# Graph layers in four stages: ScalarE's edge loads moved behind its copies in the last stage, and 56 instead of 48 units scattered in the first

## The chip, the cores and the metric

One core of a Trainium2 chip. The metric is the time of one execution on the device in microseconds, as the median of 3 runs; the profile is of one further execution.

## The reference

Two graph layers on 100,000 nodes of width 64 and 50,000 edges sorted by destination:

```python
h = relu(layernorm(x))
x = x + L0(h)      # GATv2 attention on the edges (4 heads, softmax over the edges of a node),
                   # batch norm, relu(x @ W1 + b1) @ W2 + b2, batch norm
h = relu(layernorm(x))
proj = h @ W_kernel + W_bias
hh, Q, K, V = split(proj, 4)
eta = sigmoid(Q[dst] + K[src] + edge_attr_64 @ We_kernel + We_bias)
x = x + hh + segment_sum(eta * V[src], dst)
```

All is float32. Most nodes have no incoming edge.

## The kernel before

Edges are worked in 98 units (EU) of 512, nodes in 98 tiles (NT) of 1024 rows, each in software pipelines: in step t an engine does the part with lag k of unit t - k, and rings of 2 or 4 buffers lie between the parts. The first stage gathers the ends of the edges, computes the attention for each unit, and stores its rows in o_rows; for the first EARLY units GpSimd scatters the rows into z_rows while the stage still runs, and the stage ends with a barrier behind the last of these scatters. A short second stage derives the batch norm. The third stage runs the feed-forward net over 49 pairs of edge units and then over the 98 node tiles; the remaining EU - EARLY units are scattered by GpSimd at its start, and the first node tile is loaded from z_rows only when all of them have landed. The last stage writes all node rows, then does the edges backwards, while GpSimd first gathers y_rows, and then scatters the edges' rows over the output.

In an edge step of the last stage, TensorE does the output products of unit t - 7 (L1532, L1534), the V, K and Q products of unit t - 5 (L1543 to L1546) and the flips of unit t - 4 into one pair of PSUM banks (L1556, L1557). ScalarE issues the loads of units t and t - 3, copies HS (which the V product reads), W and Oe, and then does the gate and the norm.

Of the kernel before, what the change touches and what calls it, by code (L numbers as in the profile page):

```python
# [26 lines left out]
ACT = mybir.ActivationFunctionType  # L27
# [3 lines left out]
D = 64  # L31
# [3 lines left out]
GROUPS = 4  # L35
UNIT = P * GROUPS
RING = 4
EARLY_UNITS = 48
FAR = float(1 << 22)
EPS = 1e-5  # L40
NEG_SLOPE = 0.2
# [41 lines left out]
def await_unit(eng, sem, turn, lag, per=1):  # L83

    eng.wait_ge(sem, (turn.unit(lag) + 1) * per)


def await_free(eng, sem, turn, lag, ring=RING, per=1):

    if turn.r is None and turn.base - lag < ring:  # L90
        return
    eng.wait_ge(sem, (turn.unit(lag) + (1 - ring)) * per)
# [7 lines left out]
def await_slot_free(eng, sems, turn, lag, per=16):  # L100

    if turn.r is None and turn.base - lag < RING:
        return
    eng.wait_ge(sems[turn.slot(lag)], turn.lap(lag) * per)
# [7 lines left out]
def build(nc, a, out):  # L112
# [4 lines left out]
    EU = EP // UNIT  # L117
# [23 lines left out]
    with ExitStack() as top:  # L141
# [30 lines left out]
        with ExitStack() as c:  # L172
# [21 lines left out]
            n_, e_ = Rows("nodes"), Rows("edges")  # L194
# [52 lines left out]
            pT, pS, pB, pA = ps[0:2], ps[2], ps[3:5], ps[5]  # L247
# [14 lines left out]
            scattered = sems(c, "scattered")  # L262
# [804 lines left out]
        with ExitStack() as c:  # L1067
# [59 lines left out]
            pS, pD = ps[0], ps[1]  # L1127
# [138 lines left out]
            @block.scalar  # L1266
            def _(eng):
                Wk = a["L1_gnn_W_kernel"]
                wb = a["L1_gnn_W_bias"].rearrange("(o d) -> o d", o=1)
                wc = a["L1_gnn_W_bias"].rearrange("(k d o) -> k d o", k=4, o=1)  # L1270
                eng.wait_ge(w_zeroed, 5)
                for dst, src in ((whh[0:D, 0], Wk[:, 0:D]), (whh[D:P, 1], Wk[:, 0:D]),
                                 (wke[0:D, :], Wk[:, 2 * D:3 * D]), (wke[D:P, :], a["L1_gnn_We_kernel"]),
                                 (wq[0:D, :], Wk[:, D:2 * D]), (wv[0:D, :], Wk[:, 3 * D:4 * D]),
                                 (wo[0:D, :], Wk[:, 0:D]), (wag[0:D, :], a["ident"][0:D, 0:D]),
                                 (wag[D:D + 1, :], wb[:, 0:D])):
                    eng.dma_start(dst, src).then_inc(w_loaded, 16)
                for j in range(ROWS):
                    eng.dma_start(bh[0:1, j, :], wb[:, 0:D]).then_inc(w_loaded, 16)
                for i, src in enumerate((wc[1], wc[2], a["L1_gnn_We_bias"].rearrange("(d o) -> d o", o=1), wc[3])):  # L1280
                    eng.dma_start(bq[:, i:i + 1], src).then_inc(w_loaded, 16)

                eng.wait_ge(var_ready, 1)
                eng.activation(st[:, 7], st[:, 3], ACT.Ln, bias=epsc[0:1, :]).then_inc(fold_rstd_ready, 1)
                eng.wait_ge(fold_rstd_ready, 1)
                eng.activation(st[:, 8], st[:, 7], ACT.Exp, scale=-0.5).then_inc(fold_rstd_ready, 1)

                def nodes(t):
                    if t.has(0, NT):
                        await_free(eng, n_.v2_ready, t, 0)  # L1290
                        for dst, src in ((n_.X, a["x"]), (n_.Y, y_rows)):
                            eng.dma_start(dst[:, t.slot()].rearrange("p j d -> p (j d)"),
                                          tiles(src)[t.unit()]).then_inc(n_.loaded[t.slot()], 16)
                    if t.has(4, NT):
                        await_unit(eng, turned, t, 4)
                        await_free(eng, proj_ready, t, 4)
                        eng.activation(HT[:, t.slot(4)], pT[t.slot(4, 2)][:, :], ACT.Copy).then_inc(ht_ready, 1)  # L1297
                    if t.has(3, NT):
                        deviation(eng, t, n_)
                    if t.has(2, NT):  # L1300
                        square(eng, t, n_)
                    if t.has(7, NT):
                        await_unit(eng, on_ready, t, 7)
                        eng.dma_start(tiles(out)[t.unit(7)], On[:, t.slot(7)]).then_inc(rows_stored[t.slot(7)], 16)

                def edges(t):
                    if t.has(0, EU):
                        i, s = t.unit(), t.slot()
                        u = EU - 1 - i
                        await_slot(eng, spilled, t, 0)  # L1310
                        await_free(eng, e_.v2_ready, t, 0)
                        eng.dma_start(e_.X[:, s].rearrange("p j d -> p (j d)"), x_ends[u]).then_inc(e_.loaded[s], 16)
                        eng.dma_start(e_.Y[:, s, 0:GROUPS].rearrange("p j d -> p (j d)"), ys_rows[i]
                                      ).then_inc(e_.loaded[s], 16)
                        eng.dma_start(e_.Y[:, s, GROUPS:ROWS].rearrange("p j d -> p (j d)"), yd_rows[u]
                                      ).then_inc(e_.loaded[s], 16)
                    if t.has(3, EU):
                        s = t.slot(3)
                        await_free(eng, ag_ready, t, 3)
                        await_free(eng, edge_ready, t, 3)  # L1320
                        eng.dma_start(sm[:, s],
                                      same_d.rearrange("(u o e) -> u o e", o=1, e=UNIT)[t.unit(3)]
                                      .to_broadcast([P, UNIT])).then_inc(side_loaded[s], 16)
                        eng.dma_start(HS[D:P, s],
                                      a["edge_feats"].rearrange("f (u e) -> u f e", e=UNIT)[t.unit(3)]
                                      ).then_inc(side_loaded[s], 16)
                    if t.has(5, EU):
                        await_unit(eng, edge_turned, t, 5)
                        await_free(eng, edge_ready, t, 5)
                        eng.activation(HS[0:D, t.slot(5)], pS[0:D, :], ACT.Copy).then_inc(hs_ready, 1)  # L1330
                    if t.has(4, EU):
                        s, s2 = t.slot(4), t.slot(4, 2)
                        u = EU - 1 - t.unit(4)
                        await_unit(eng, e_.xf_ready, t, 4)
                        await_free(eng, edge_turned, t, 4, 2)
                        for g in range(GROUPS):
                            mm = eng.activation(W[:, s2, GROUPS + g, 1], e_.xf[:, s, GROUPS + g], ACT.Copy,
                                                scale=live[:, u, 1, g:g + 1])
                        mm.then_inc(x2_ready, 1)
                    if t.has(7, EU):  # L1340
                        await_unit(eng, out_ready, t, 7)
                        await_slot_free(eng, scattered, t, 7, 16 * GROUPS)
                        eng.activation(Oe[:, t.slot(7)].rearrange("p g d -> p (g d)"),  # L1343
                                       pO[t.slot(7, 2)][:, 0:GROUPS * D], ACT.Copy).then_inc(oe_ready, 1)
                    if t.has(5, EU):
                        s2 = t.slot(5, 2)
                        await_unit(eng, edge_ready, t, 5)
                        await_free(eng, softplus_ready, t, 5, 2)
                        eng.activation(EX[:, s2], pE[s2][0:D, :], ACT.Exp,  # L1349
                                       bias=bt[:, 2:3], scale=-1.0).then_inc(ex_ready, 1)  # L1350
                        await_unit(eng, ex_ready, t, 5)
                        await_free(eng, gate_ready, t, 5, 2)
                        eng.activation(SP[:, s2], EX[:, s2], ACT.Ln, bias=ones[0:D, 0:1]
                                       ).then_inc(softplus_ready, 1)
                        await_unit(eng, softplus_ready, t, 5)
                        await_free(eng, ms_ready, t, 5, 2)
                        eng.activation(GT[:, s2], SP[:, s2], ACT.Exp, scale=-1.0).then_inc(gate_ready, 1)
                    if t.has(2, EU):
                        square(eng, t, e_)
                    if t.has(3, EU):  # L1360
                        deviation(eng, t, e_)

                eng.wait_ge(bt_ready, 3)
                eng.wait_ge(w_zeroed, ZEROED)
                pipeline(eng, NT, DEPTH, nodes)
                eng.wait_ge(live_ready, 3)
                unrolled_edges(edges)
# [265 lines left out]
```

## Time and profile before

| | |
|---|---|
| time, median of 3 | 3781.54 us (3777.65 to 3784.18) |
| the profiled execution: its time, its span | 3773.53 us, 3771.7 us |
| busy share of the span | TensorE 84%, VectorE 82%, GpSimd 60%, ScalarE 49% |
| granted TensorE clock, mean of 400 to 1400 us, and of 1600 to 1700 us | 1.00, 1.00 |
| the same in each 100 us of 2900 to 3700 us | 0.88 to 0.91 |
| busy in 2900 to 3700 us (82 edge steps) | TensorE 693.8 us, VectorE 603.9 us, ScalarE 390.0 us |
| early scatters, L417 | 192, mean 1208 ns, 64.9 us idle between them |
| late scatters, L904 | 200, mean 972 ns, 63.9 us idle between them |
| TensorE's longest wait for the load of z_rows, 1680 to 1840 us | 31.2 us |
| scatters over the output, L1259 | 392, from 2863.5 us |

Times are from the start of the span. The granted clock is a share of TensorE's full speed. "Idle" is the time for which an engine waited just ahead of an instruction, put down to the event that came last before it went on. Matmuls are pipelined, and their ends are modelled.

### The profile page before, as it was taken

The numbers are of one execution on the slowest core, as the hardware profiler recorded it, in microseconds if no ns is written. First come the engines' busy times: TensorE is split into PE (matmuls) and PEld (weight loads), VectorE is DVE, ScalarE is ACT, GpSimd is POOL, SyncE is SP. The second block draws the span as 40 slices with busy tenths as digits, with TensorE's granted clock in tenths as the row PEclk, the third lists the DMA queues.
The fourth block names the chain that finished last, engine by engine and source line by source line (L and its number), as shares of the span: only waits on it lengthen the run. The fifth ranks groups of instructions, "written<-read, shape, count | busy, mean of one in ns | idle before, by whom it ended". The sixth has DMA issues, their size and how long they took to land. (4 is left out here: it accounts for less than half of the span.)

```text
span 3771.7 us, 55606 instructions
## 1 busy us (share of the span) xinstructions
PE 3157.1 (84%) x14530; PEld 1576.3 (42%) x14530; DVE 3078.2 (82%) x4798; ACT 1854.6 (49%) x3876; POOL 2248.5 (60%) x1964
## 2 busy tenths in 40 slices
PE   5768999999999997996999975666766888888887
PEld 0013444444444444442444433444433444444444
DVE  8988999999999997663655659999975777777776
ACT  5655665555655553442555542333333444444444
POOL 6777777777777774774000008888877444444444
PEclk9999999999999998998999997888787888998888
DMA  7872222222223222542333336666653333333332
GB/s 229 248 237 77 79 75 78 78 76 78 76 77 78 73 71 81 169 131 83 109 111 108 111 98 188 201 201 201 200 163 99 108 105 103 109 105 103 105 103 65
DMA packets 364530, 451.91 MB, mean 120 GB/s; under 512 B 97655, under 2 KB 199270, under 8 KB 364374
## 3 DMA queue, kind: packets, MB, share of 16 engines
q10 hardware_dynamic: 178946, 258.12, 21.8%
q1 hardware_dynamic: 122708, 133.04, 11.3%
q0 software_dynamic: 62720, 58.88, 7.2%
q8 instruction: 72, 1.18, 0.1%
q14 instruction: 84, 0.69, 0.1%
HBM read 287.27 MB, written 167.99 MB: 121 GB/s over the span
## 5 line engine op out<-in xcount | busy, mean ns | idle before, releaser
L407 POOL DMA_INDIRECT Gr<-in_x,gidx x784 | 905.8, 1155 | 253.6 <-issue 224.5
L1248 POOL DMA_INDIRECT Gr<-y_rows,gidx x392 | 492.0, 1255 | 614.1 <-DMA gidx<-in_src_groups 494.9
L1259 POOL DMA_INDIRECT out_rows<-Oe,sidx x392 | 424.1, 1082 | 476.2 <-ACT Oe L1343 383.9
L941 ACT ACTIVATE R<-ps,b1c 128x512 f32<-128x512 f32 x294 | 202.9, 690 | 348.1 <-PE ps L1052 332.1
L1450 DVE TENSOR_TENSOR_SCAN HD<-sm,HD,ps 128x512 f32<-128x512 f32 x97 | 124.1, 1279 | 234.8 <-PE ps L1557 234.8
L1052 PE MATMUL ps<-XT,w 64*128 64x512 f32 x1176 | 293.9, 618 | 0.0
L1041 PE MATMUL ps<-R,w 128*64 128x512 f32 x1176 | 286.5, 608 | 1.1 <-ACT R L941 0.7
L990 DVE TENSOR_SCALAR R<-ps,b1c 128x512 f32<-128x512 f32 x294 | 220.5, 750 | 81.4 <-PE ps L1052 76.2
L463 PE MATMUL ps<-B,sel 128*128 128x512 f32 x392 | 195.0, 620 | 105.4 <-DVE B L738 105.4
L555 ACT ACTIVATE HT<-ps 128x512 f32<-128x512 f32 x98 | 58.5, 597 | 436.6 <-PE ps L473 434.5
L1543 PE MATMUL ps<-HS,wv 128*64 128x512 f32 x196 | 148.8, 852 | 145.7 <-ACT HS L1330 145.7
L417 POOL DMA_INDIRECT z_rows<-Os,oidx x192 | 232.0, 1208 | 64.9 <-issue 58.3
L904 POOL DMA_INDIRECT z_rows<-late,late_idx x200 | 194.4, 972 | 106.0 <-issue 63.9
L650 DVE TENSOR_TENSOR_SCAN GM<-ps,GM,PR 128x512 f32<-128x512 f32 x194 | 245.4, 1265 | 0.0
L498 PE MATMUL ps<-HT,wlr 128*128 128x512 f32 x392 | 196.2, 623 | 5.4 <-ACT HH L557 5.3
L1510 PE MATMUL ps<-bh,ones 128*128 128x512 f32 x196 | 140.4, 805 | 70.6 <-ACT HT_s L1297 70.6
L1349 ACT ACTIVATE EX<-ps,bt 64x512 f32<-64x512 f32 x98 | 66.9, 682 | 257.8 <-PE ps L1546 257.8
L1557 PE MATMUL ps<-flip,W_s 128*128 128x128 f32 x784 | 192.7, 328 | 0.0
L483 PE MATMUL ps<-wfq,GM 128*128 128x64 f32 x1568 | 187.0, 273 | 3.2 <-DVE GM L650 3.2
L483 PEld LDWEIGHTS ps<-wfq,GM 128*128 128x128 f32 x1568 | 184.0, 193 | 4.9 <-DVE GM L650 3.3
L1297 ACT ACTIVATE HT_s<-ps 128x512 f32<-128x512 f32 x98 | 58.5, 597 | 257.5 <-PE ps L1521 257.5
L505 PE MATMUL ps<-LK,att_relu 128*4 128x512 f32 x392 | 184.2, 592 | 0.0
(200 smaller groups left out, 7681.1 us busy)
## 6 DMA issues: line engine op xcount, KB each, us to landing
X_nodes<-in_x ACTq DMA_DIRECT2D x196, 256.0 KB, 3.0
X_edges<-x_ends ACTq DMA_DIRECT2D x196, 256.0 KB, 2.7
z_rows<-hn ACTq DMA_DIRECT2D x98, 256.0 KB, 2.1
x_ends<-Gr SPq DMA_DIRECT2D x98, 256.0 KB
Zt<-z_rows SPq DMA_DIRECT2D x98, 256.0 KB
y_rows<-Y SPq DMA_DIRECT2D x98, 256.0 KB
Y_nodes<-y_rows ACTq DMA_DIRECT2D x98, 256.0 KB, 3.2
out_rows<-On ACTq DMA_DIRECT2D x98, 256.0 KB
```

Source lines behind the costliest of these rows:

```text
L407: eng.indirect_dma_start(out=Gr[:, t.slot(), 2 * g + side, :], out_offset=None, in_=a["x"], in_offset=bass.IndirectOffsetOnAxis(ap=gidx[:, ...
L417: eng.indirect_dma_start(out=z_rows, out_offset=bass.IndirectOffsetOnAxis(ap=oidx[:, t.slot(), g:g + 1], axis=0), in_=Os[:, t.slot(), g, : ...
L463: eng.matmul(pB[k][:, :], sel[:, k, :], B[:, t.slot(6, 2)], start=True, stop=True).then_inc(share_spread, 1)
L483: mm = eng.matmul(pA[:, g * D:g * D + D], GM[:, t.slot(7), k, g * P:g * P + P], wfq[:, k, :], start=(k == 0), stop=(k == 1))
L498: eng.matmul(pT[k][:, :], wlr[:, k * P:k * P + P], HT[:, t.slot(4, 2)], start=True, stop=True).then_inc(pre_ready, 1)
L650: eng.tensor_tensor_scan(GM[:, s, k], pB[k][:, :], PR[:, t.slot(6, 2), k], 0.0 if t.first(6) else GM[:, (s - 1) % RING, k, UNIT - 1:UNIT], ...
L941: eng.activation(R[:, t.slot(1, 2), 0, k], pH[2 * k][:, :], ACT.Relu, bias=b1c[:, k:k + 1]).then_inc(relu_a, 1)
L990: eng.tensor_scalar(R[:, t.slot(1, 2), 1, k], pH[2 * k + 1][:, :], b1c[:, k:k + 1], 0.0, ALU.add, ALU.max).then_inc(relu_v, 1)
L1041: mm = eng.matmul(o[q * D:q * D + D, :], w2[:, k, :], R[:, t.slot(2, 2), q, k], start=(k == 0), stop=(k == 1))
L1052: eng.matmul(pH[2 * k + q][:, :], w1[q * D:q * D + D, k * P:k * P + P], XT[q * D:q * D + D, t.slot(1)], start=True, stop=True).then_inc(hi ...
L1248: eng.indirect_dma_start(out=Gr[:, i % RING, g, :], out_offset=None, in_=y_rows, in_offset=bass.IndirectOffsetOnAxis(ap=gidx[:, EU - 1 - i ...
L1259: eng.indirect_dma_start(out=out, out_offset=bass.IndirectOffsetOnAxis(ap=sidx[:, i, g:g + 1], axis=0), in_=Oe[:, i % RING, g, :], in_offs ...
```

## The change

EARLY_UNITS goes from 48 to 56, so GpSimd scatters 32 more groups of 128 rows in the first stage and 32 fewer (168 for 200) in the third. In the last stage's edge step ScalarE issues its five loads (X, two of Y, sm, HS's lower half) behind the copies of HS, W and Oe instead of ahead of them. All waits stay with their instructions.

```diff
-EARLY_UNITS = 48
+EARLY_UNITS = 56
...
                 def edges(t):
+                    if t.has(5, EU):
+                        await_unit(eng, edge_turned, t, 5)
+                        await_free(eng, edge_ready, t, 5)
+                        eng.activation(HS[0:D, t.slot(5)], pS[0:D, :], ACT.Copy).then_inc(hs_ready, 1)
+                    if t.has(4, EU):
+                        ...
+                        for g in range(GROUPS):
+                            mm = eng.activation(W[:, s2, GROUPS + g, 1], e_.xf[:, s, GROUPS + g], ACT.Copy,
+                                                scale=live[:, u, 1, g:g + 1])
+                        mm.then_inc(x2_ready, 1)
+                    if t.has(7, EU):
+                        await_unit(eng, out_ready, t, 7)
+                        await_slot_free(eng, scattered, t, 7, 16 * GROUPS)
+                        eng.activation(Oe[:, t.slot(7)].rearrange("p g d -> p (g d)"),
+                                       pO[t.slot(7, 2)][:, 0:GROUPS * D], ACT.Copy).then_inc(oe_ready, 1)
                     if t.has(0, EU):
                         i, s = t.unit(), t.slot()
                         u = EU - 1 - i
                         await_slot(eng, spilled, t, 0)
                         await_free(eng, e_.v2_ready, t, 0)
                         eng.dma_start(e_.X[:, s].rearrange("p j d -> p (j d)"), x_ends[u]).then_inc(e_.loaded[s], 16)
                         ...
                         eng.dma_start(HS[D:P, s],
                                       a["edge_feats"].rearrange("f (u e) -> u f e", e=UNIT)[t.unit(3)]
                                       ).then_inc(side_loaded[s], 16)
-                    if t.has(5, EU):
-                        await_unit(eng, edge_turned, t, 5)
-                        ...
-                    if t.has(4, EU):
-                        ...
-                    if t.has(7, EU):
-                        ...
```

The minus lines are the three blocks that the plus lines put ahead of the loads.

## Rows read from the trace of the kernel before

**Rows 1.** Groups by line, 2900 to 3700 us: count | busy, mean | idle, releaser.

```profile
L1543 PE MATMUL ps<-HS,wv 128*64 128x512 f32 x163 | 123.3, 848 | 106.2 <-ACT HS L1330 106.2
```

**Rows 2.** Timeline, one edge step: start us, us, engine line [idle before <-releaser].

```profile
3306.20 0.59 ACT L1330 ACTIVATE HS<-ps 64x512 f32<-64x512 f32 x1 [2.27 <-DVE v_edges L1180]
...
3309.66 0.68 ACT L1349 ACTIVATE EX<-ps,bt 64x512 f32<-64x512 f32 x1 [1.66 <-PE ps L1546]
...
3312.51 0.21 ACT L1225 ACTIVATE rstd_edges<-lnv_edges 128x8 f32<-128x8 f32 x1
...
3314.99 0.59 ACT L1330 ACTIVATE HS<-ps 64x512 f32<-64x512 f32 x1 [2.28 <-DVE v_edges L1180]
```

**Rows 3.** Timelines: last early scatter, next stage's first VectorE work, first load of z_rows.

```profile
1455.53 1.20 POOL L417 DMA_INDIRECT z_rows<-Os,oidx  x1 [0.30 <-issue]
...
1485.37 0.68 DVE L760 TENSOR_REDUCE st<-ps 1x64 f32<-1x512 f32 x1 [2.76 <-PEq L158]
...
1758.38 0.34 SPq L871 DMA_DIRECT2D Zt<-z_rows  x1
```

More of the change, by code:

```diff
@@ L1306, in edges @@
                 def edges(t):
+                    if t.has(5, EU):
[3 more added lines that the diff above has]
+                    if t.has(4, EU):
+                        s, s2 = t.slot(4), t.slot(4, 2)
+                        u = EU - 1 - t.unit(4)
+                        await_unit(eng, e_.xf_ready, t, 4)
+                        await_free(eng, edge_turned, t, 4, 2)
+                        for g in range(GROUPS):
[7 more added lines that the diff above has]
+                                       pO[t.slot(7, 2)][:, 0:GROUPS * D], ACT.Copy).then_inc(oe_ready, 1)
                     if t.has(0, EU):
@@ L1326, in edges @@
                                       ).then_inc(side_loaded[s], 16)
-                    if t.has(5, EU):
-                        await_unit(eng, edge_turned, t, 5)
-                        await_free(eng, edge_ready, t, 5)
-                        eng.activation(HS[0:D, t.slot(5)], pS[0:D, :], ACT.Copy).then_inc(hs_ready, 1)
-                    if t.has(4, EU):
[L1332 to L1339, printed above, removed]
-                    if t.has(7, EU):
[L1341 to L1344, printed above, removed]
                     if t.has(5, EU):
```

## The prediction

> In the last stage the edge steps run as a loop between TensorE and ScalarE. TensorE stands still once a step, before the V product, until ScalarE has copied HS: 106.2 us in the 82 steps between 2900 and 3700 us, 1.3 us a step [rows 1]. The copy is not late for its data. ScalarE ends rstd at 3312.72 and starts the HS copy at 3314.99, and the 2.27 us between hold only the five edge loads that it issues [rows 2]. They have no wait that ends last: the data were spilled, and the slots freed, long before.
>
> With the loads behind the copies, HS is ready while TensorE still does the output products of the step, so the 1.3 us go. The loads then fall mostly into the 1.66 us in which ScalarE waits ahead of EX [rows 2], and EX hardly moves. A step at full clock takes 8.79 us (HS to HS, rows 2) and should take about 7.5; VectorE, with 604 us busy in 82 steps, 7.4 us each, lies just under that. The mean step is 9.7 us now, because the granted clock is about 0.89; where TensorE was this closely busy (400 to 1400 and 1600 to 1700 us) it was 1.00, so I expect the clock to rise as well. The scatters, and with them the end, start only after the gathers, at 2863 us, so about 93 steps gain: 120 us if the clock stays, 93 x (9.7 - 7.6) = 195 us if it is full; likeliest 175.
>
> First stage: 32 more scatters of 1.5 us, the last few 1.28, run on from 1456.7 us to about 1502 and land about 1504, while the stage now ends at about 1485: 19 us more [rows 3]. Later 32 x 1.28 = 41 us fewer precede the load of z_rows at 1758.38 [rows 3], for which TensorE waits 31.2 us; this wait goes, with some slow clock after it. Net gain about 14 us.
>
> The strongest way to a slower kernel is that the five issues delay EX by more than its idle time, so that ScalarE sets the step and it grows by 0.6 us, with the 19 us of the first stage on top: 3840 us.
>
> I predict 3592 us, range 3565 to 3655. Chances: faster 0.97, same 0.01, slower 0.02.

## The result, and the profile after

The changed kernel takes 3559.4 us (median of 4, 3559.0 to 3560.3) against 3779.6 us before on the same chip: ratio 0.9417, 95% interval 0.9400 to 0.9433, or 220 us less. Its profiled execution took 3559.70 us (span 3557.9 us), against 3773.53 us (span 3771.7 us) before; the traces therefore have 213.8 us to explain.

Windows of the changed kernel in the last stage: the length of each, then for each engine the busy time (x instructions), then the granted clock, the DMA share and GB/s.

```profile
core 0: us, PE busy (x) PEld busy (x) DVE busy (x) ACT busy (x) POOL busy (x), PEclk, DMA share, GB/s
...
2900.00:3000.00 100.00, 100.00 (x513) 61.41 (x513) 99.63 (x149) 64.14 (x162) 59.88 (x58) 1.00 0.46 137
3000.00:3100.00 100.00, 99.94 (x510) 61.05 (x508) 99.51 (x149) 64.55 (x160) 55.17 (x55) 1.00 0.47 141
3100.00:3200.00 100.00, 99.77 (x516) 61.73 (x515) 99.29 (x148) 64.69 (x165) 53.07 (x54) 1.00 0.46 135
```

TensorE and VectorE are both full, and the clock is 1.00 where it was 0.88 to 0.91. The group that answers to [rows 1], between 2950 and 3450 us:

```profile
L1543 PE MATMUL ps<-HS,wv 128*64 128x512 f32 x134 | 71.8, 618 | 0.4 <-ACT HS L1310 0.2
```

The idle time ahead of the V product has gone (0.4 us in 67 steps, where it was 106.2 us in 82), and a pass of it takes 618 ns instead of 848. In the kernel before, the five loads filled the time from the end of rstd (3312.72) to the HS copy (3314.99); the queue of ScalarE there:

```profile
3312.57 0.34 ACTq L1312 DMA_DIRECT2D X_edges<-x_ends  x1
3312.94 0.46 ACTq L1313 DMA_DIRECT2D Y_edges<-ys_rows  x1
3313.42 0.45 ACTq L1315 DMA_DIRECT2D Y_edges<-yd_rows  x1
3313.97 0.42 ACTq L1321 DMA_DIRECT2D sm<-same_d  x1
3314.42 0.47 ACTq L1324 DMA_DIRECT2D HS<-in_edge_feats  x1
```

and TensorE there, from the last of the output products to the V product:

```profile
3313.95 0.39 PE L1534 MATMUL ps<-wag,AG 128*128 128x64 f32 x2
3315.64 1.42 PE L1543 MATMUL ps<-HS,wv 128*64 128x512 f32 x2 [1.30 <-ACT HS L1330]
```

The timeline of ScalarE in one step of the changed kernel, which answers to [rows 2]:

```profile
3204.93 0.59 ACT L1310 ACTIVATE HS<-ps 64x512 f32<-64x512 f32 x1
3205.42 1.05 ACT L1317 ACTIVATE W_s<-xf_edges,live 128x64 f32<-128x64 f32 x4
3206.66 0.38 ACT L1323 ACTIVATE Oe<-ps 128x256 f32<-128x256 f32 x1 [0.19 <-PE ps L1534]
3206.72 0.34 ACTq L1330 DMA_DIRECT2D X_edges<-x_ends  x1
3207.09 0.46 ACTq L1331 DMA_DIRECT2D Y_edges<-ys_rows  x1
3207.58 0.45 ACTq L1333 DMA_DIRECT2D Y_edges<-yd_rows  x1
3208.12 0.39 ACTq L1339 DMA_DIRECT2D sm<-same_d  x1
3208.55 0.48 ACTq L1342 DMA_DIRECT2D HS<-in_edge_feats  x1
3209.38 0.68 ACT L1349 ACTIVATE EX<-ps,bt 64x512 f32<-64x512 f32 x1 [2.34 <-PE ps L1546]
...
3212.22 0.21 ACT L1225 ACTIVATE rstd_edges<-lnv_edges 128x8 f32<-128x8 f32 x1
3212.36 0.59 ACT L1310 ACTIVATE HS<-ps 64x512 f32<-64x512 f32 x1
```

The profile puts the copy's wait of 2.27 us before the change down to VectorE's L1180. With the copy ahead of the loads no wait is left before it, so it was the issues that held it. The HS copy now starts where rstd ends, the issues lie in ScalarE's wait for the Q product (over by 3209.03, EX at 3209.38), and the step is 7.43 us from HS to HS. At the end of the first stage and the first load of z_rows, answering to [rows 3]:

```profile
1498.56 0.97 POOL L417 DMA_INDIRECT z_rows<-Os,oidx  x1 [0.30 <-issue]
...
1503.70 0.68 DVE L760 TENSOR_REDUCE st<-ps 1x64 f32<-1x512 f32 x1 [21.30 <-PEq L158]
```

```profile
1740.44 0.67 SPq L871 DMA_DIRECT2D Zt<-z_rows  x1
```

The first stage ends 18.3 us later (1503.70 for 1485.37), but the load of z_rows goes out 17.9 us earlier, and no wait of TensorE for it is left. These marks put the whole difference in place; they are starts of the groups L760 (it works once behind the first stage and once behind the third) and L1259:

| | before | after | change |
|---|---|---|---|
| first work after the first stage | 1485.4 | 1503.7 | +18.3 |
| first work after the third stage | 2250.2 | 2234.2 | -16.0 in all, so the second and third stages gave 34.3 |
| first scatter over the output | 2863.5 | 2850.3 | -13.2 in all |
| first to last scatter over the output | 899.1 | 698.4 | -200.7 |

So 200.7 of the 213.8 us come from the phase in which the edge steps run beside the output's scatters.

### The profile page after: what moved, and what is told of

It reads as the page before. It is cut to its first block and busy times, and to the rows that moved or that the text cites. A ratio compares the mean times of both kernels' runs of the same rounds, so it can differ in the third digit from the quotient of the medians.

```text
span 3557.9 us, 55680 instructions
## 1 busy us (share of the span) xinstructions
PE 3052.7 (86%) x14530; PEld 1551.9 (44%) x14530; DVE 3078.1 (87%) x4798; ACT 1856.9 (52%) x3876; POOL 2230.8 (63%) x1964
## 5 line engine op out<-in xcount | busy, mean ns | idle before, releaser
L1259 POOL DMA_INDIRECT out_rows<-Oe,sidx x392 | 401.1, 1023 | 298.5 <-ACT Oe L1323 204.2
L417 POOL DMA_INDIRECT z_rows<-Os,oidx x224 | 265.1, 1183 | 74.8 <-issue 66.9
L904 POOL DMA_INDIRECT z_rows<-late,late_idx x168 | 163.7, 974 | 71.6 <-issue 53.7
L1052 PEld LDWEIGHTS ps<-XT,w 64*128 64x128 f32 x1176 | 101.7, 187 | 188.6 <-issue 188.6
L1556 PE MATMUL ps<-flip,W_s 128*64 128x128 f32 x784 | 165.7, 293 | 16.3 <-DVE W_s L1469 16.3
```

The costliest lines, as they stand in the source:

```text
L417: eng.indirect_dma_start(out=z_rows, out_offset=bass.IndirectOffsetOnAxis(ap=oidx[:, t.slot(), g:g + 1], axis=0), in_=Os[:, t.slot(), g, : ...
L1052: eng.matmul(pH[2 * k + q][:, :], w1[q * D:q * D + D, k * P:k * P + P], XT[q * D:q * D + D, t.slot(1)], start=True, stop=True).then_inc(hi ...
L1259: eng.indirect_dma_start(out=out, out_offset=bass.IndirectOffsetOnAxis(ap=sidx[:, i, g:g + 1], axis=0), in_=Oe[:, i % RING, g, :], in_offs ...
```

## The experiments

All ran in 3 rounds beside the kernel before. The first four shared a chip (before: 3780.5 us), the fifth ran on another (before: 3779.4 us).

### 56 early units alone

```diff
-EARLY_UNITS = 48
+EARLY_UNITS = 56
```

> The kernel before with 56 early units alone; the edge loads stay ahead of the copies. In the two traces the changed kernel ends its first stage 18.3 us later and starts its last stage 16.0 us earlier, so if the two halves of the change are independent this run takes 3780 - 16 = about 3764 us, and its edge steps keep their 9.55 us and a granted clock near 0.90. The rival, that the early units also speed up the last stage (fewer scatters in flight, another start of the gathers), gives a time clearly under 3755 us and steps shorter than 9.5 us.

Measured: 3766.4 us, ratio 0.9965 (0.9953 to 0.9978), 14.1 us less. The first stage ends at 1504.1 us and the third at 2236.0 us, as in the changed kernel. The edge steps are those of before: clock 0.85 to 0.91, and 906.1 us from the first to the last scatter over the output (899.1 before; executions of the kernel before differ by up to 15 us). The early units give 14 us, and no gain of the last stage is theirs.

### The loads behind the copies alone

```diff
-EARLY_UNITS = 56
+EARLY_UNITS = 48
```

(against the changed kernel)

> The kernel before with ScalarE's five edge loads behind the three copies, and still 48 early units. If the loads alone make the last stage shorter: 3559 + 16 = about 3576 us, first stage and stall for z_rows as before, edge steps of 7.43 us, TensorE about 100% busy at a granted clock of 1.00. If the early units have a part in it, over 3590 us.

Measured: 3576.9 us, ratio 0.9460 (0.9444 to 0.9476), 203.7 us less. TensorE waits 32.1 us for z_rows as before, the clock is 1.00 in every 100 us from 2900 to 3500 us, and the scatters over the output take 699.3 us. The two halves add up: 14.1 + 203.7 = 217.8 of 220.2 us.

### The idle time filled with work

The kernel before, with four matmuls whose result nobody reads, ahead of the output products in each edge step:

```diff
+FILL = 4
...
                         o = pO[t.slot(7, 2)]
+                        for q in range(FILL):
+                            eng.matmul(o[:, 2 * P:3 * P], ident[:, :], ones[:, :], start=True, stop=True)
                         for g in range(GROUPS):
```

> The kernel before (loads ahead of the copies, 48 early units) with four matmuls of 128x128 whose result nobody reads put ahead of the output products of each edge step, 1.4 us of TensorE work at full clock; everything else waits as before. It splits the gain of a step (9.55 to 7.40 us) into the idle time and the clock. Theory one: the clock of the last stage is low because TensorE stands still 1.3 us in each step. Then the filler takes the place of the idle time, the granted clock of 2900 to 3700 us rises from 0.90 to about 1.00, the step goes to 8.8 to 8.9 us, and the kernel takes 3780 - 93 x 0.7 = about 3715 us. Theory two: the clock is low for another reason (the matmuls of this stage, their operands, the loads running beside them), and rises in the changed kernel for that reason. Then the clock stays near 0.90, nothing is won, and the filler, longer at the lower clock, may add up to 1 us a step: 3780 to 3870 us.

Measured: 3702.1 us, ratio 0.9792 (0.9775 to 0.9808), 78.4 us less with more work done. The windows of this kernel:

```profile
2900.00:3000.00 100.00, 95.07 (x517) 61.14 (x517) 84.52 (x127) 54.25 (x138) 53.19 (x50) 1.00 0.40 121
3000.00:3100.00 100.00, 95.56 (x523) 61.88 (x522) 83.64 (x124) 54.96 (x137) 50.67 (x47) 1.00 0.37 114
```

and its HS copies, with the V product between them:

```profile
3200.03 0.59 ACT L1331 ACTIVATE HS<-ps 64x512 f32<-64x512 f32 x1 [2.27 <-DVE v_edges L1181]
...
3200.67 1.07 PE L1546 MATMUL ps<-HS,wv 128*64 128x512 f32 x2 [0.39 <-ACT HS L1331]
...
3208.83 0.59 ACT L1331 ACTIVATE HS<-ps 64x512 f32<-64x512 f32 x1 [2.28 <-DVE v_edges L1181]
```

The HS copy comes as late as before, yet the step shown is 8.80 us. Over 93 steps the mean is 8.73 us in place of 9.55 (Oe copies from 2874.54 to 3686.42, and in the kernel before 888.5 us from 2869.65 to 3758.1). TensorE's 1.3 us of idle time are down to 0.4, and the clock went to 1.00 with them, in all windows from 2900 to 3600 us. So the low clock of the stage came from the idle time, and not from its operations or loads, all of which are still there. It was 13 us faster than expected: the filler took about 0.9 us and not 1.4, less than the idle time, and so added nothing to the step.

Not every idle time of about 1 us does this. In the first stage of the kernel before, 400 to 1400 us, TensorE waits too:

```profile
L463 PE MATMUL ps<-B,sel 128*128 128x512 f32 x330 | 162.8, 615 | 88.2 <-DVE B L738 88.2
```

The 88.2 us are 83 waits of 1.06 us, one in every 12.0 us, and the clock stayed at 1.00. Whether the length of a wait or how often it comes makes the difference, no run here separates.

How the low clock looked in the kernel before, in 2 us windows of one slow step:

```profile
3324.00:3326.00 2.00, 0.84 (x8) 0.70 (x7) 2.00 (x5) 0.52 (x2) 0.00 (x0) 1.00 0.68 226
3326.00:3328.00 2.00, 1.88 (x3) 0.65 (x4) 2.00 (x4) 1.29 (x6) 0.43 (x1) 0.62 0.68 208
3328.00:3330.00 2.00, 2.00 (x3) 0.46 (x2) 2.00 (x4) 0.00 (x0) 1.70 (x2) 0.53 0.11 37
3330.00:3332.00 2.00, 2.00 (x11) 1.10 (x9) 0.55 (x1) 1.32 (x2) 1.39 (x3) 1.00 0.04 14
```

TensorE is busy 0.84 of the first 2 us, the clock then falls to near half (1.2 of 2.4 GHz) while the V, K and Q products run, and comes back. Such a step takes 10.46 us (here HS copies at 3325.48 and 3335.94), one without it 8.79 us [rows 2]. The mixture of the two is 9.8 us between 2900 and 3700 us; the 9.55 also hold the shorter steps at the end. By the Trainium skill, TensorE: Matmul & The Clock Gate, section "A second HAM failure mode: psum-queue depth-cycling", brief idle times between groups of matmuls set the clock swinging between its two levels in another kernel, a bf16 one; this trace and this run agree (0.90 with 1.3 us of idle time in a step, 1.00 with 0.4 us).

### Only the HS copy ahead of the loads

```diff
                         eng.activation(HS[0:D, t.slot(5)], pS[0:D, :], ACT.Copy).then_inc(hs_ready, 1)
-                    if t.has(4, EU):
-                        ...
-                    if t.has(7, EU):
-                        ...
                     if t.has(0, EU):
                         ...
                     if t.has(3, EU):
                         ...
+                    if t.has(4, EU):
+                        ...
+                    if t.has(7, EU):
+                        ...
                     if t.has(5, EU):
                         s2 = t.slot(5, 2)
```

(against the changed kernel)

> The changed kernel with only the copy of HS ahead of the five loads; the copies of W and Oe are behind them again. If what the change removed is the delay of the V product, which reads HS, this is as fast as the changed kernel: the W copy then ends about 4 us after the flips of the step before, and the flips that read it start about 4.9 us after them, so 3559 us, give or take 6. If the earlier copies of W and Oe (the flips' operand and the scatters' data) carry part of the gain, the time goes up by a share of the 200 us: over 3580 us.

Measured: 3558.6 us, ratio 0.9416 (0.9400 to 0.9432), the same as the changed kernel; clock 1.00, 697.2 us of scatters over the output. Where the copies of W and Oe stand is of no account; the gain is that of the HS copy, which the V product reads.

### Three of the five loads ahead again

```diff
                 def edges(t):
+                    if t.has(0, EU):
+                        ...
+                        eng.dma_start(e_.Y[:, s, GROUPS:ROWS].rearrange("p j d -> p (j d)"), yd_rows[u]
+                                      ).then_inc(e_.loaded[s], 16)
                     if t.has(5, EU):
                         await_unit(eng, edge_turned, t, 5)
                         ...
-                    if t.has(0, EU):
-                        ...
```

(against the changed kernel)

> The changed kernel with three of the five loads (X and the two of Y, 1.37 us of issue) ahead of the HS copy again, the two for unit t - 3 (0.9 us) behind the copies. In the changed kernel the V product starts 1.63 us after the HS copy starts, and at the least 0.65 us after it, so ScalarE has 0.98 us to spare there; in the kernel before, 2.27 us of issue less 0.98 make the 1.29 us of idle time. If this is the law, 1.37 - 0.98 = 0.4 us of idle time come back in each step: 7.8 us a step and about 3559 + 93 x 0.4 = 3596 us if the clock stays full. If this short idle time costs the clock too, more than that, up to 3680 us. If instead each load ahead of the copy costs its share of the 200 us, 3559 + 200 x 1.37 / 2.27 = 3680 us as well, but with an idle time of about 0.8 us a step.

Measured: 3593.7 us, ratio 0.9508 (0.9488 to 0.9527), 34 us over the changed kernel. Groups and timeline of this kernel:

```profile
L1543 PE MATMUL ps<-HS,wv 128*64 128x512 f32 x128 | 68.6, 618 | 22.7 <-ACT HS L1320 22.7
```

```profile
3203.02 0.59 ACT L1320 ACTIVATE HS<-ps 64x512 f32<-64x512 f32 x1 [1.27 <-issue]
...
3203.66 1.07 PE L1543 MATMUL ps<-HS,wv 128*64 128x512 f32 x2 [0.29 <-ACT HS L1320]
...
3210.80 0.59 ACT L1320 ACTIVATE HS<-ps 64x512 f32<-64x512 f32 x1 [1.26 <-issue]
```

The idle time is 22.7 / 64 = 0.35 us a step in the mean (0.29 in the step shown, and more in a few) and the step 7.78 us, 0.35 more than in the changed kernel; 93 x 0.35 = 33 us, which is the 34 measured. The clock stays at 1.00 in all windows of 2900 to 3500 us. So the cost isn't in proportion to the issue time ahead of the copy: what lies within about 1 us of slack is free, the rest counts in full, and of the two idle times, 0.35 and 1.3 us a step, only the longer costs the clock as well.

## Why the direction was right and the size too small

**The main cause.** In each edge step of the last stage ScalarE issued five edge loads, 2.27 us, between its last operation of the norm (rstd) and the copy of HS, the operand of TensorE's V product. In the step read, rstd ended at 3312.72 us, TensorE had output products left until 3314.34 (1.62 us), and the V product can start 0.65 us after the copy does, so TensorE stood still for 2.27 + 0.65 - 1.62 = 1.3 us before it. Moving the loads behind the copy took this away, and the granted clock of the stage, 0.88 to 0.91 before, went to 1.00. With that move alone, and the 48 early units kept, the kernel took 3576.9 us against 3780.5 us: 203.7 of the 220 us. With only the copy of HS put ahead of the loads, and those of W and Oe left behind them, it took 3558.6 us, as much as the full change (3559.4 us).

**The gain has two parts, and both were forecast.** The idle time itself, and a clock that rises once TensorE no longer stands still. The kernel before, given four useless matmuls a step to fill the idle time, had its granted clock go from 0.90 to 1.00 and took 3702.1 us, 78 us less. In the traces the scatters over the output, beside which the edge steps run, lasted 899.1 us before, 822.5 us with the filler, and 698.4 us after the change: 77 us are the clock, and the remaining 124 us, 1.33 us in each of 93 steps, the idle time. The forecast had 120 us for the idle time.

**The step that missed: the last stage was put at 175 us, and gave 200.7.** The prediction named 120 us for a clock that stays low and 195 us for one that is full, and took 175 as the likeliest, a hedge between the two. The rows it had read (1.00 where TensorE was closely busy) spoke for full, and in all windows from 2900 to 3500 us it was full. That is 20 us. The other 6 us are what is left of two errors in the sum for a full clock, 93 x (9.7 - 7.6). The step after was put at 7.6 us and came to 7.40 in the mean of the 93 (7.43 in a typical one), 19 us more gain. The step before was put at 9.7 us, about the 800 us by 82 steps of 2900 to 3700 us, and was 9.55 in the mean of the same 93, 14 us less. That the full-clock sum came so near is in part this offset.

**A second miss lies in the base.** The terms were worked out from the profiled execution, 3773.5 us, and taken off the median of 3781.5 us; 8 us were thus left in the forecast. Where in the kernel these 8 us lie, no trace shows; executions of the kernel before ranged from 3772.1 to 3786.9 us, those of the changed kernel from 3559.0 to 3560.3. 175 + 14 was forecast and 213.8 measured between the traces, 25 us more; with the 8 us of the base this makes the 33 us between 3592 and 3559.4. The range ended at 3565 us, 5.6 us above the measured time.

**The early units came out as said.** Forecast: the first stage 19 us longer, the wait of 31 us for z_rows gone, 14 us net. Measured: 18.3 us longer, no wait left, the last stage starting 16.0 us earlier; with 56 early units alone the kernel took 3766.4 us against 3780.5 us, 14.1 us less. By the time of the first scatter over the output 13.2 us of the 16.0 were left, as the gathers ahead of it took 2.8 us longer.

**The way to a slower kernel did not open.** It was that the issues, now ahead of EX (the first operation of the gate, which reads the Q product's result), would delay it by more than ScalarE's idle time there. In the changed kernel they end at 3209.03 and EX starts at 3209.38, when the Q product is done: 0.35 us to spare in a step of 7.43 us. The price set on this way, 3840 us, does not follow from its terms: 93 x 0.6 us and the 19 us of the first stage on top of 3781.5 make 3856.

**What stays open:** which engine sets the 7.43 us. TensorE is busy 99.8 to 100% and VectorE 99.3 to 99.6% of each 100 us; no run separated them.

## What to carry to other kernels

A DMA issue held ScalarE's queue for 0.34 to 0.48 us in the steps shown; on an engine that also makes an operand of the bounding engine, put the issues where that engine waits for something else, behind the copy that is waited for. The cost of what stands ahead of such a copy is its time less the slack that the bounding engine's other work gives (with three loads ahead of it the copy came 1.26 us behind rstd; less 1.0 us of slack this leaves 0.3 us, and 0.35 us a step were measured), so moving part of it can be enough. When an idle time of TensorE is to be removed, read the granted clock of the stage too, and if the idle time is why it is low, count the work at full clock: here that was 77 us on top of 124. Whether it is why can be tried first by filling the idle time with useless work.

## What the runs showed of the hardware

Idle times much shorter than a step lowered TensorE's clock: 1.3 us of idle time in each step went with a granted clock of 0.85 to 0.91, in which the V and K products ran near half clock in some steps (10.46 us) and at full clock in others (8.79 us). With 0.35 us of idle time in a step (three of the five loads ahead of the HS copy) and with 0.4 us (the useless matmuls added to the kernel before) it was 1.00 in each 100 us of 2900 to 3500 us. In the first stage waits of 1.06 us, one in every 12.0 us, left it at 1.00 too; what lies between these and the 1.3 us in each 8.8 us was not tried. Work without a use, in the place of the idle time, made the kernel before 78 us faster.
